# Moving the normalisation and transposes of one batch behind the first attention maxima

**Profile.** The page is one execution under the profiler, slowest core; times in us unless marked ns, Lnnn a source line. Parts: engine busy times, 40 slices in busy tenths (PEclk is TensorE's granted clock), DMA queues, the critical chain, the costliest instruction groups (busy, mean ns, idle before and its releaser), DMA issues.

```text
span 389.3 us, 8431 instructions
## 1 busy us (share of the span) xinstructions
PE 356.9 (92%) x3163; PEld 289.5 (74%) x3163; DVE 231.2 (59%) x707; ACT 143.2 (37%) x300; POOL 175.6 (45%) x295
## 2 busy tenths in 40 slices
PE   8599999999999797999999999798999999999980
PEld 4369999999966464666767666566699999999660
DVE  4988944322233788687785968679658974233220
ACT  3221111111110343697685767577442111111110
POOL 2041433476212334377777756477803334662221
PEclk9889999999999999999999999999999999999995
DMA  8969940259701647332714425100300101498000
GB/s 260 411 242 361 339 173 29 70 202 313 293 14 61 200 120 99 80 60 47 127 52 83 86 46 112 50 20 12 108 15 29 55 29 58 128 355 335 27 26 13
DMA packets 28003, 50.01 MB, mean 128 GB/s; under 512 B 4812, under 2 KB 21584, under 8 KB 26930
## 3 DMA queue, kind: packets, MB, share of 16 engines
q1 hardware_dynamic: 20082, 24.89, 23.2%
q0 software_dynamic: 4656, 21.83, 16.0%
q10 hardware_dynamic: 3216, 2.67, 2.6%
HBM read 34.88 MB, written 6.82 MB: 107 GB/s over the span
## 4 chain that ended last, share of the span: by engine, by line
PE 68%; DMA 6%; DVE 6%; POOL 4%; SPq 3%; issue 3%; ACT 2%; POOLq 0%; ACTq 0%
PE bank L1109 29%; PE bank L1135 14%; PE bank L1532 4%; PE bank L1582 3%; PE bank L1614 3%; PE bank L1359 2%; PE bank L1071 2%; DMA area<-x2d 2%; PE bank L1099 2%; PE bank L581 2%; DMA area<-JV 2%; POOL area L1601 2%; SPq L1476 2%; PE bank L1646 2%; DVE mxa L1549 2%
## 5 line engine op out<-in xcount | busy, mean ns | idle before, releaser
L1109 PEld LDWEIGHTS bank<-area,W 128*128 128x128 f32 x1024 | 118.9, 192 | 2.4 <-ACT area L1212 1.1
L1109 PE MATMUL bank<-area,W 128*128 128x128 f32 x1024 | 119.9, 275 | 0.2 <-ACT area L1212 0.2
L1291 DVE TENSOR_TENSOR area<-area,bank 128x512 f32<-128x512 f32 x34 | 23.4, 687 | 66.5 <-issue 46.1
L1135 PE MATMUL bank<-W,area 128*128 128x256 f32 x256 | 60.9, 381 | 0.0
L1592 ACT ACTIVATE area<-bank 128x512 f32<-128x512 f32 x96 | 53.0, 597 | 17.9 <-PE bank L1582 17.4
L1601 POOL TENSOR_SCALAR_AFFINE_SELECT area<-area 128x512 f32<-128x512 f32 x64 | 42.2, 668 | 33.5 <-ACT area L1592 33.1
L1549 DVE TENSOR_REDUCE mxa<-bank 128x2 f32<-128x512 f32 (+2 forms) x96 | 51.1, 549 | 9.8 <-PE bank L1536 8.7
L1223 ACT ACTIVATE area<-bank 128x512 f32<-128x512 f32 x34 | 20.3, 597 | 95.5 <-PE bank L1109 89.0
L1135 PEld LDWEIGHTS bank<-W,area 128*128 128x128 f32 x256 | 46.1, 190 | 5.8 <-issue 0.8
L956 POOL DMA_INDIRECT out<-area,sidx x17 | 17.1, 1005 | 57.3 <-DVE area L1276 55.1
L956 POOL DMA_INDIRECT x2d<-area,sidx x17 | 17.7, 1044 | 55.7 <-DVE area L1276 41.0
(11 more groups left out here) (210 smaller groups left out, 519.5 us busy)
## 6 DMA issues: line engine op xcount, KB each, us to landing
W<-wall SPq DMA_DIRECT2D x24, 512.0 KB, 7.1
area<-area SPq DMA_DIRECT2D x42, 128.0 KB, 3.9
area<-x SPq DMA_DIRECT2D x8, 256.0 KB, 5.3
area<-x2d SPq DMA_DIRECT2D x8, 256.0 KB, 5.1
rows<-area ACTq DMA_DIRECT2D x8, 256.0 KB, 2.7
area<-JV SPq DMA_DIRECT2D x40, 32.0 KB, 3.4
area<-area SPq DMA_DIRECT2D x12, 64.0 KB, 2.6
area<-x,gidx POOLq DMA_INDIRECT x18, 3.5
```

The source lines that it names most:

```text
L1109: last = pe.matmul(ps[:, i * P:(i + 1) * P], W[:, w:w + P], xT[:, j % 2, c, :], start=(c == 0), stop=(c == C - 1))
L1135: last = pe.matmul(y, hT[:, n % 2, i, :], W[:, bass.ds(off + at, H)] if mixed(n) else W[:, off + at:off + at + H], start=(i == 0), stop=(i ...
L1291: v.tensor_tensor(out, sil[:, n % 2, :], bank[2 + n % 2][:], ALU.mult).then_inc(f_h[l], 1)
```

**Old kernel.**

- median of 3 runs: 392.7 us (391.04 to 393.1)
- the profiled execution, its time: 391.04 us
- its span: 389.3 us
- mean granted TensorE clock: 0.981
- PE busy: 356.9 us (92%)
- PEld busy: 289.5 us (74%)
- DVE busy: 231.2 us (59%)
- ACT busy: 143.2 us (37%)
- POOL busy: 175.6 us (45%)

**Computes.**

```python
x = x + 0.5 * ffn(layernorm(x), router_w, gate_w, up_w, down_w)
x = x + attention(layernorm(x), Wq, bq, Wk, bk, Wv, bv)
x = x + 0.5 * ffn(layernorm(x), router_w, gate_w, up_w, down_w)

def ffn(x, ...):            # 8 experts, inner width 512; each token goes to its best expert
    route = sigmoid(x @ router_w)
    e, prob = argmax(route), max(route)
    return prob * ((silu(x @ gate_w[e]) * (x @ up_w[e])) @ down_w[e])

def attention(x, ...):      # 16 query heads in 4 groups, head width 16, causal
    q, k, v = x @ Wq + bq, x @ Wk + bk, x @ Wv + bv
    return softmax(causal(q @ k.T / 4)) @ v
```

**Change tried.** The third Newton iteration group of the layer norm moves from DVE to Pool. The normalisation of batch 2 on DVE, its transposes on PE and the projections of batch 2 move into the loop over the chunks of maxima; its evacuation on ACT moves behind the two high casts of batch 1. The two copies of batch 0's middle key third are issued by ACT and no longer by Pool, and count on `a_qa`. Two warm-up matmuls go.

```diff
@@ zero_rows, ffn_pool: the semaphore is renamed
-                        ...).then_inc(s_plain, 16)
+                        ...).then_inc(s_zd, 16)
@@ a_stack_k
-        def a_stack_k(eng, b, part, done=None):
+        def a_stack_k(eng, b, part):
...
-                    done or (a_qs[r] if b else a_qa), 16)
+                    a_qs[r] if b else a_qa, 16)
@@ a_max_pe
             if n == 0:
-                pe.wait_ge(s_plain, 16 * (1 + K_PART.count(1)))
-                pe.wait_ge(a_qa, 16 * (len(Q_PART) + len(K_PART) - K_PART.count(1)))
+                pe.wait_ge(a_qa, 16 * (len(Q_PART) + len(K_PART)))
@@ attention_pe
             a_proj_kv(1, PRO_KV[1])
-            ln_transpose(1, 2, PRO_T[2])
-            warm(2, bank[0])
             pe.wait_ge(s_one, 16)
             for n in range(3 * AHEAD):
                 a_max_pe(n)
                 if n == 0:
                     a_vt_pe(1, PRO_KV[1])
-                if n == 2:
+                if n == 3:
+                    ln_transpose(1, 2, PRO_T[2])
+                if n == 5:
                     pe.wait_ge(a_q32, 1)
                     a_proj_q(2, PRO_Q[2], (0,))
-                if n == 4:
+                if n == 7:
                     a_proj_q(2, PRO_Q[2], (1,))
-                if n == 6:
+                if n == 9:
                     pe.wait_ge(a_v, 1)
                     pe.wait_ge(a_k32, 1)
                     a_proj_kv(2, PRO_KV[2])
@@ gpsimd
             ln_newton(1, 1, seen)
-            a_stack_k(p, 0, 1, s_plain)
+            ln_newton(1, 2, seen)
             a_split_dve2(1, p)
@@ scalar
             a_split_act3(0)
             a_stack_k(a, 0, 0)
+            a_stack_k(a, 0, 1)
             ln_evacuate(1, 1, PRO_T[1])
             a_split_act(1, PRO_Q[1])
             a_vt_act(1, PRO_KV[1])
-            ln_evacuate(1, 2, PRO_T[2])
             a_high_q(1)
             a_high_k(1)
+            ln_evacuate(1, 2, PRO_T[2])
             a_split_act3(1)
@@ vector
             a_split_v(0, PRO_KV[0])
-            ln_newton(1, 2, seen, v)
-            ln_apply(2)
             a_split_k(1, PRO_KV[1])
             for n in range(3 * AHEAD):
                 a_max_dve(n)
+                if n == 2:
+                    ln_apply(2)
```

More of the change, by code:

```diff
@@ L388, in macaron @@
         s_fin = [sem(f"s_fin{l}") for l in range(2)]
-        s_plain = sem("s_plain")
+        s_zd = sem("s_zd")
         s_most = sem("s_most")
@@ L1020, in zero_rows @@
             p.dma_start(x2d[0:S, :].rearrange("(t p) f -> p t f", p=P),
-                        zeros.rearrange("p (t f) -> p t f", t=TB)).then_inc(s_plain, 16)
+                        zeros.rearrange("p (t f) -> p t f", t=TB)).then_inc(s_zd, 16)
         def ffn_pool(l, seen):
@@ L1040, in ffn_pool @@
                 if l == 0 and j == 1:
-                    p.wait_ge(s_plain, 16)
+                    p.wait_ge(s_zd, 16)
                 scatter(l, j - 1)
```

**Effect.** Slower: a run takes 0.51% more time than it did.

The changed kernel took 394.6 us (median of 15 runs, 392.13 to 397.04); the kernel before, run beside it, 392.72 us. The ratio is 1.0051, with a 95% interval of 1.0029 to 1.0074: slower by half a per cent, or 2.0 us. The profiled execution took 395.01 us, with a span of 393.3 us, 4.0 us more than the profiled one of the kernel before.

What follows compares the result with a forecast made beforehand. The prediction took the attention prologue, 131 to 157 us, to decide all: 392.7 + 2.1 for later copies - 0.3 absorbed by SP's backlog = 394.5, less a little for earlier first maxima: 394.3 us, range 392.3 to 396.6 us.

Steps and rivals of the forecast that it cites:

- The late copies of batch 1: Attention prologue: batch 1's copies, behind middle casts held by batch 2's evacuation, come about 2.1 us later; attention starts 1.8 us later.
- The start of the first maxima: Batch 1's first cast could start some 0.8 us earlier; two key copies on ACT take back 0.6, leaving about 0.2 us.
- earlier first maxima: End of the sum: a little taken off 394.5 us for first maxima starting earlier in the prologue, giving 394.3 us.
- Nothing is made good later: After the prologue: PE is 96% busy from 157 us on, so attention's 1.8 us later start is not recovered.

**Why the prediction was right in its number and wrong in its mechanism.**

The forecast was 394.3 us, slower by 1.6 us, and the changed kernel took 394.6 us. That the numbers agree is luck: the term that the forecast rests on cost nothing, and two terms that it had too small or not at all came to about the same sum.

**The main cause.** Two costs, each estimated at 0.7 to 1 us. First, ACT issues two more DMA copies ahead of its evacuation of batch 1: four issues lie between 136.98 and 139.81 us, and the evacuation, which had waited for PE, started 8.69 us after that of batch 0 and not 7.71 us. With only the issuer changed in the kernel before, it was the same 8.69 us, the first exponential came 0.66 us later, and the mean over 12 executions was 393.9 us where the kernel before had 392.9 us. Second, PE is left idle more, since the transposes of batch 2 now wait for a normalisation that stands behind three maxima on DVE, and its granted clock falls more often or for longer. In the profiled one PE was busy for 2.00 us of 3.30 us before 147.0 us, and from there to 153.3 us the clock was granted at 0.50, 1.2 GHz. The stretches from the evacuation of batch 1 to the first exponential then took 22.34 us; with warm-up matmuls in the idle time they took 19.60 us at full clock, and 19.52 us before the change. Over 47 executions of the changed kernel the mean granted clock was 0.9738, over 55 of the kernel before 0.9762. Estimated from these, 0.0024 x 394 = 0.9 us of full-clock time was withheld; in the profiled prologue 3.4 us withheld cost 2.7 us, and at that rate it is 0.7 us of time. This is the clock of the whole kernel, with falls outside the prologue in it. With the copies back on Pool and four warm-up matmuls ahead of the transposes, the reordered kernel took 392.44 us, a ratio to before of 0.9997 (0.9973 to 1.0020). Each repair alone left a mean of 393.6 to 393.7 us, where before and changed had 392.9 and 394.7 us; their intervals overlap, and with the copies back on Pool alone only 2 of 12 executions had a mean clock of 0.970 or less (19 of 47 in the changed kernel, 4 of 55 before), so that repair may have given back clock too. The split into halves is an estimate and the sum is what is shown.

The Trainium skill says, in "TensorE: Matmul & The Clock Gate", Part 1, that the default state is throttled and that activity releases the throttle. By that rule a fall belongs behind idle time, and the trace agrees: 0.50 behind the thin stretch, with PE busy throughout it, and 1.00 from 153.3 us on. A thin stretch is not followed by a fall each time, though: from 128 to 131 us PE was busy for 1.17 of 3.00 us both in the profile before, with the clock at 1.00 behind it, and in that of the changed kernel with the copies back on Pool, with the clock at 0.57 from 131 to 135 us. So only counts over many executions show what the reordering did to the clock.

**The late copies of batch 1 (the step that failed).** The prediction said that the middle casts of batch 1 stand behind an evacuation that now waits for DVE and PE, that the copies behind them come 2.1 us later, and that attention starts 1.8 us later because its maxima wait for them. The first half is nearly right: from the evacuation of batch 1 to the middle cast it went from 6.64 to 8.66 us, 2.0 us more, and to the issue of the last copy from 10.79 to 12.48 us, 1.7 us more. The second half is wrong. The wait for the copies, 0.80 us before the change, vanished. With warm-up matmuls in the idle time, and so at full clock, the last copy was issued 2.96 us before the first maximum of batch 1 started, with no wait for a transfer between, since the maxima of batch 0 come later as well: the transpose of their negated values stood 14.16 us behind the evacuation of batch 1 before (138.01 to 152.17 us) and 14.71 us with the idle filled (141.34 to 156.05 us). So the reordering moves one chain by 0.55 us. From that transpose to the first exponential it gets 0.47 us back (5.36 us before, 4.89 us with the idle filled): the 0.80 us of waiting is gone, but the next normalisation on DVE takes 1.56 us in place of 0.71 us. Putting the casts ahead of the evacuation brought the last copy forward, to 7.26 us before the maximum that needs it, and the kernel took 395.82 us.

**The start of the first maxima.** The prediction said that the two copies that ACT now issues take back 0.6 us of an earlier start and leave a gain of 0.2 us at batch 1's first cast. They moved the evacuation ahead of it by 0.98 us. From the evacuation of batch 0 to that cast it was 12.46 us before (130.30 to 142.76) and 12.68 us after (131.16 to 143.84), so nothing was left. The forecast also took a little off for earlier first maxima. The first one came 12.21 us behind the evacuation of batch 0 before and 12.61 us after, 0.4 us later: PE waited 0.43 us for a copy of batch 0 that started at 139.18 us, behind ACT's other issues, and landed 4.46 us later.

**The granted clock.** The prediction has no term for it. The one profiled execution before had a clock of 1.00 in the whole prologue, and the forecast puts no price on the idle time that PE is left with when two warm-up matmuls and the transposes ahead of the maxima go. By the estimate above it is a term of about half of the result.

**Nothing is made good later.** The prediction said so because PE is nearly full behind the prologue. It held for the next 18 us, in which PE is busy for 17.23 us in both kernels, and failed further on: the wait of PE for a copy of a later batch, some 88 us behind the first exponential, fell from 2.13 to 1.51 us. In the four profiled kernels in which Pool issues the two middle key copies it is 2.10 to 2.13 us, and in three of the four in which ACT issues them 1.51 to 1.57 us (2.10 us in the fourth). Why is open.

What stays open: in about half of its executions (27 of 55) the kernel before has a mean clock below 0.9755 too, and its profile, of an execution at 0.981, shows no fall in the prologue. Seven warm-up matmuls in its gap at 151 to 153 us gave a ratio of 0.9976 (0.9943 to 1.0009). The profiled execution of that run, at 0.973, had falls at 131 to 135 us and 247 to 251 us and none at the gap, so executions of the kernel before with a low clock can owe it to places that the change doesn't touch. Of the eight profiles four show an early fall between 131 and 137 us and three a late one between 247 and 255 us; why they come in some executions and not in others no run here shows.

**What to carry to other kernels.**

When operations are moved off the front of a chain, look at what PE does in the hole that they leave: a wait of 1 us in front of four transposes was followed by a fall of the clock that cost 2.7 us in the profiled execution. Read the granted clock of many executions, and not of one profile, before taking it as fixed. A DMA issue on an engine's own list is work of that engine: two copies ahead of an evacuation moved it by 0.98 us, though each carries 32 KB and nobody waited for Pool, which had issued them before. And when one chain is found to set a wait, ask what else comes later with it: a copy that is 2 us late costs nothing if its reader is late too.

**What the runs showed of the hardware.**

- DVE's normalisation (f32, SBUF to SBUF, two operations) took 1.96 us in place of 0.72 us when Pool's subtractions ran beside it. The Trainium skill, in "SBUF — State Buffer", "Who interferes with whom", says that `tensor_scalar` on DVE can, in the modes that use two ports, contend with GpSimd for a shared pair of ports, where one blocks until the other's instruction has ended. The trace agrees in kind: DVE's row begins at 145.93 us, beside a Pool row that ends at 146.48 us and one of 1.15 us that starts at 146.59 us. In the changed kernel the next normalisation took 1.56 us beside a Pool row of 1.38 us.
- At the lower clock level the half projections of batch 2 (four matmuls of 128x256, f32) took 1.85 us of the chain and not 1.10 us, the figure of the changed kernel with warm-up matmuls in PE's idle time. From the evacuation of batch 1 to the first exponential the granted clock withheld 0.09 x 8.18 + 0.19 x 14.16 = 3.4 us of full-clock time, and the stretch was 2.7 us longer, since PE is on the path there for most of it.
- ACT's four issues took 2.83 us, 0.7 us each, and an ACT operation behind them did not start before they had ended.
